# Squaring the keys on ScalarE instead of GpSimd in a cross-attention kernel

**Profile.** One profiled execution on the slowest core, in us unless ns is written; L12 is line 12 of the kernel. 1 busy time (PEld: TensorE's weight loads), 2 busy tenths in 40 slices (PEclk: granted clock), 3 DMA queues, 4 the chain that ended last, 5 costly groups with the idle time before them and its releaser, 6 DMA issues. The chain is left out here.

```text
span 1421.1 us, 42538 instructions
## 1 busy us (share of the span) xinstructions
PE 1320.9 (93%) x16104; PEld 1077.8 (76%) x16104; DVE 1016.6 (72%) x1811; ACT 734.4 (52%) x1335; POOL 630.8 (44%) x554
## 2 busy tenths in 40 slices
PE   6879999999999999999999999999999899974896
PEld 3467888788888878888887888788787677754795
DVE  7847787777777777776777787777767666666764
ACT  2335555555565555565555555555564333334653
POOL 2336454554646454554635454554544312111465
PEclk9989999999999999999999999999999899986999
DMA  7041110210110120111112110210100100006886
GB/s 264 15 169 68 45 32 17 95 30 19 65 51 29 32 90 22 32 40 73 32 31 74 39 32 17 96 32 17 68 27 2 65 1 32 31 36 208 215 186 139
DMA packets 35099, 91.27 MB, mean 64 GB/s; under 512 B 4039, under 2 KB 7626, under 8 KB 33418
## 3 DMA queue, kind: packets, MB, share of 16 engines
q1 hardware_dynamic: 28064, 72.38, 15.3%
q0 software_dynamic: 6432, 16.32, 5.1%
q10 hardware_dynamic: 434, 0.08, 0.0%
HBM read 71.93 MB, written 36.01 MB: 76 GB/s over the span
## 5 line engine op out<-in xcount | busy, mean ns | idle before, releaser
L1101 POOL TENSOR_TENSOR ksq<-kc 128x512 f32<-128x512 f32 x200 | 293.1, 1466 | 409.2 <-DVE kc L1147 405.1
L1010 ACT COPY v_sb<-psum 128x512 f32<-128x512 f32 x192 | 112.6, 587 | 325.8 <-PE psum L106 325.8
L1153 DVE TENSOR_REDUCE kss<-ksq 128x16 f32<-128x512 f32 x200 | 137.2, 686 | 170.9 <-POOL ksq L1101 170.9
L1028 ACT ACTIVATE probs<-psum 128x1024 f32<-128x1024 f32 x208 | 201.2, 1023 | 26.0 <-PE psum L1332 19.1
L1094 POOL TENSOR_TENSOR y_lo<-y_sb,y_hi 128x256 fp32r<-128x256 f32 x190 | 170.6, 898 | 94.1 <-ACT y_hi L983 93.8
L1332 PE MATMUL psum<-qbd,k 64*128 64x128 f32 x3328 | 211.9, 278 | 0.1
L1202 DVE TENSOR_TENSOR total<-total,probs 128x1024 f32<-128x1024 f32 x160 | 204.9, 1281 | 1.4 <-ACT probs L1028 1.2
L1332 PEld LDWEIGHTS psum<-qbd,k 64*128 64x128 f32 x3328 | 193.3, 188 | 14.0 <-issue 6.3
L106 PE MATMUL psum<-wk_hi,y_hi 128*128 128x512 f32 x400 | 176.7, 442 | 14.1 <-issue 8.7
L1147 DVE TENSOR_TENSOR kc<-psum,bk_sb 128x512 f32<-128x512 f32 x200 | 136.7, 684 | 43.0 <-PE psum L106 39.1
L996 ACT ACTIVATE k<-psum,cols_sb 128x512 f32<-128x512 f32 x192 | 150.7, 785 | 21.6 <-PE psum L87 21.6
(11 more groups left out here) (272 smaller groups left out, 2049.8 us busy)
## 6 DMA issues: line engine op xcount, KB each, us to landing
y_sb<-in_y SPq DMA_DIRECT2D x48, 512.0 KB, 3.7
slots_dram<-in_blank SPq DMA_DIRECT2D x9, 2080.0 KB
expert_raw<-in_experts SPq DMA_DIRECT2D x8, 1024.0 KB, 6.9
x_sb<-slots_dram SPq DMA_DIRECT2D x23, 260.0 KB, 3.1
x_sb<-in_x SPq DMA_DIRECT2D x1, 1536.0 KB, 10.2
wq<-in_wq SPq DMA_DIRECT2D x4, 256.0 KB, 5.0
xa_wo<-in_wo SPq DMA_DIRECT2D x1, 1024.0 KB, 12.1
y_tail<-in_y_tail SPq DMA_DIRECT2D x8, 128.0 KB, 21.5
```

Source lines behind the costliest of these rows:

```text
L1028: nc.scalar.activation(probs[:, buf(u), :], psum[:, bank:bank + 2, :].rearrange("p a n -> p (a n)"), ACT.Exp, scale=SCALE).then_inc(s["ex" ...
L1101: nc.gpsimd.tensor_tensor(sq[:, buf(n)], kc[:, buf(n)], kc[:, buf(n)], ALU.mult).then_inc(s["ksq"], 1)
L1153: nc.vector.tensor_reduce(ss[:, buf(n)], head_view(sq[:, buf(n)]), AX_X, ALU.add).then_inc(s["krd"], 1)
```

**Old kernel.**

| quantity | value |
|---|---|
| time, median of 3 runs | 1425.36 us (1422.78 to 1426.85) |
| the profiled execution | 1422.92 us, span 1421.1 us |
| PE busy | 1320.9 us (93%) |
| DVE busy | 1016.6 us (72%) |
| ACT busy | 734.4 us (52%) |
| POOL busy | 630.8 us (44%) |
| squares on POOL, 128x512 | x200, 293.1 us, mean 1466 ns |
| value evictions on ACT, 128x512 | x192, 112.6 us, mean 587 ns |
| span 340 to 600 us (260 us) | PE 256.40, DVE 193.56, ACT 148.59, POOL 133.50 us busy |
| granted TensorE clock in that stretch | 1.00 |

**Reference program.**

```python
def _ln(t, w, b):                      # EPS = 1e-06, over the 32 features of a head
    m = jnp.mean(t, axis=-1, keepdims=True)
    v = jnp.var(t, axis=-1, keepdims=True)
    return (t - m) * jax.lax.rsqrt(v + EPS) * w + b
kv = jnp.concatenate([y_main @ Wk + bk, y_main @ Wv + bv], axis=-1)
kv = kv.reshape(b, s2, H, 2 * HD)      # H = 16, HD = 32
k = _ln(kv[..., :HD], kn_w, kn_b)
v = kv[..., HD:]
ctx = _attn(qT, k.transpose(0, 2, 1, 3), v.transpose(0, 2, 1, 3))
```

**Modification.** ScalarE squares the biased keys of a chunk directly in front of its eviction of the values of the same chunk. GpSimd keeps the low parts of the context (`y_lo`), now in a list of their own. Waits and buffers stay as they were. The same is done in the part ahead of the loop.

```diff
+                def square(i, n):
+                    i, n = at(i, n, PROJ)
+                    act.wait_ge(s["kb"], projected(i, n))
+                    act.wait_ge(s["krd"], projected(i, last_user(n)))
+                    nc.scalar.activation(sq[:, buf(n)], kc[:, buf(n)], ACT.Square).then_inc(s["ksq"], 1)
...
                         for j in range(3):
                             if j < len(project):
+                                square(i, project[j])
                                 v_evac(i, project[j])
                             if j < len(turned):
                                 k_evac(i, turned[j])
...
-                def square(i, n):
-                    i, n = at(i, n, PROJ)
-                    pool.wait_ge(s["kb"], projected(i, n))
-                    pool.wait_ge(s["krd"], projected(i, last_user(n)))
-                    nc.gpsimd.tensor_tensor(sq[:, buf(n)], kc[:, buf(n)], kc[:, buf(n)], ALU.mult).then_inc(s["ksq"], 1)
-
                 def chunks(i, group, room):
-                    project, high = projections(group + 2, room), projections(group + 3, room)
-                    for j in range(3):
-                        if j < len(project):
-                            square(i, project[j])
-                        if j < len(high):
-                            y_low(i, high[j])
+                    for n in projections(group + 3, room):
+                        y_low(i, n)
```

More of the change, by code:

```diff
@@ L969, in _ @@
                     act.sem_inc(s[stage], PROJ)
+                act.sem_inc(s["ksq"], PROJ)
                 act.sem_inc(s["ex"], UNITS)
@@ L1039, in first @@
                 def first(guarded):
+                    square(0, 0)
                     y_high(0, 2)
                     v_evac(0, 0)
+                    square(0, 1)
                     y_high(0, 3)
@@ L1044, in first @@
                     seeds(0, [0, 1])
+                    square(0, 2)
                     v_evac(0, 2)
@@ L1047, in first @@
                     k_evac(0, 0)
+                    square(0, 3)
                     v_evac(0, 3)
@@ L1084, in _ @@
             def _(pool):
-                pool.sem_inc(s["ksq"], PROJ)
                 pool.sem_inc(s["ylo"], PROJ + EARLY)
@@ L1095, in y_low @@
                                             ALU.subtract).then_inc(s["ylo"], 1)
-                def square(i, n):
-                    i, n = at(i, n, PROJ)
-                    pool.wait_ge(s["kb"], projected(i, n))
-                    pool.wait_ge(s["krd"], projected(i, last_user(n)))
-                    nc.gpsimd.tensor_tensor(sq[:, buf(n)], kc[:, buf(n)], kc[:, buf(n)], ALU.mult).then_inc(s["ksq"], 1)
-                def chunks(i, group, room):
-                    project, high = projections(group + 2, room), projections(group + 3, room)
-                    for j in range(3):
-                        if j < len(project):
-                            square(i, project[j])
-                        if j < len(high):
-                            y_low(i, high[j])
-                def first(guarded):
[L1112 to L1119, removed]
+                def chunks(i, group, room):
+                    for n in projections(group + 3, room):
+                        y_low(i, n)
+                def first(guarded):
+                    for n in range(2, 6):
+                        y_low(0, n)
                     chunks(0, 0, GR)
```

**Outcome.** Run time went down by 1.2%.

| | median | range | ratio to before, 95% interval |
|---|---|---|---|
| before | 1425.36 us | 1422.78 to 1426.85 (5 runs, three of them those of the table ahead of the prediction) | |
| after the change | 1407.67 us | 1406.77 to 1409.96 (5 runs) | 0.9881 (0.9866 to 0.9896) |

What follows compares the result with a forecast made beforehand. The prediction took TensorE to set the pace in the cross-attention. Winning 5 to 6 us of its waits for `kn` and about 2 us for `kc`, 7.5 us in all, gave 1418 us, range 1410 to 1427 us.

Steps and rivals of the forecast that it cites:

- The mechanism: Cross-attention: a ScalarE square at 0.59 us cuts VectorE's last-square wait from 1.15 to about 0.65 us; `kn` follows 0.3 to 0.5 us earlier.
- the sum of the path: TensorE's waits in the cross-attention: 5 to 6 us won for `kn` and about 2 us for `kc`, 7.5 us in all.
- about 0.3 us in each of 19 waits: In front of the transposes of the normalised keys `kn`, where TensorE waits 9.6 us: 5 to 6 us won.
- about 2 of the 5.4 us for `kc`: TensorE waits 5.4 us for the biased keys `kc`; about 2 us of that was expected to go.
- mostly issue: TensorE's idle time in the cross-attention beyond 9.6 us for `kn` and 5.4 us for `kc`, put down mostly to issue.
- Most of what VectorE gains stays off the path: VectorE waits 170.9 us for squares before its sums; most of its gain was not expected to shorten the kernel.
- The price on ScalarE: 200 squares, 117 us, on an engine 52% busy; most fit its 325.8 us idle before value evictions, which also wait for VectorE's bias.
- The slack of 1.2 us in front of the next values: Between a value eviction's end, 642.56 us, and the next value projection, 643.76 us: room for a square of 0.59 us.
- The feared path to about 1430 us: Late `kc` delays square and value eviction; TensorE waits for the bank, 0.06 us over 192 chunks, 12 us; slower had chance 0.12.

**Why the prediction was right in direction and wrong in size.**

The forecast was 1418 us, within 1410 to 1427 us, and the kernel took 1407.67 us: the gain was 17.7 us where 7.4 us were expected.

**The main cause.** Before the change VectorE, with its instructions and the time it stood still for GpSimd's squares, was too slow for TensorE in some groups, and TensorE waited for it: for the scaled keys `kn` in front of a transpose, and for the key bias that frees the bank of the projected keys. The faster square took 125 us of waiting and 26 us of instruction time off VectorE, and VectorE was no limit any more. That the squares are only one way to do this was shown directly. With the squares left on GpSimd and VectorE's running sums of the probabilities (`total`) cut to half the columns (160 of them, 1281 to 681 ns each, 96 us less for these additions, and the waits for squares unchanged at 171.2 us; the kernel leaves out half of the row sums) the kernel took 1408.55 us. The same cut on top of the change gave nothing more (1408.73 us). With the squares on VectorE itself, the link from bias to sum as short as on ScalarE but VectorE's list nearly as long as before, it took 1418.75 us.

The sum of VectorE's instructions in the whole kernel and its waits for squares puts most runs in order. That VectorE's list is what counts is read from this order; no trace gives its length against TensorE's group by group.

| kernel | instructions + waits for squares | time |
|---|---|---|
| before | 1016.6 + 170.9 = 1188 us | 1425.36 us |
| squares on VectorE | 1142.0 + 0 = 1142 us | 1418.75 us |
| only the last square of each group moved to ScalarE | 995.5 + 133.4 = 1129 us | 1408.92 us |
| only the other squares moved | 1019.9 + 81.6 = 1102 us | 1409.3 us |
| squares on GpSimd, halved running sums | 915.1 + 171.2 = 1086 us | 1408.55 us |
| after the change | 990.8 + 45.9 = 1037 us | 1407.67 us |

From 1129 us down, nothing to speak of is won.

**The mechanism: right.** The prediction had the square on ScalarE at 0.59 us (measured 0.63), VectorE's wait for a last square at 0.65 us (measured 0.70 instead of 1.15; its own terms, 1.15 less 1.04 plus 0.59, give 0.70 too), `kn` earlier and TensorE's waits for it shorter.

**The step that failed: the sum of the path.** It read "about 0.3 us in each of 19 waits, 5 to 6 us, and about 2 of the 5.4 us for `kc`: 7.5 us in all". Three things went wrong in it, and the first is the largest.

- It priced only waits that the profile names, and called the rest of TensorE's idle time "mostly issue"; from 80 to 1120 us the profile puts 0.2 us of it to that. From one matmul's start to the next, the gain at the transposes of `kn` was 7.3 us and that in front of the key projections 6.3 us, three times the 2 us given to it. The recorded waits at the same places fell by 6.5 and 2.2 us. Matmuls of 0.39 us recorded length start every 0.23 us, so gaps of up to 0.16 us pass for busy time.
- It left out a third place. At the end of each batch TensorE also waits for the running sum `total`. The profile named 2.2 us for it in 6 places. By the start times 3.8 us went. These 3.8 us are no proof of a shorter VectorE list, as the paragraph on GpSimd below shows.
- It took one saving of 0.3 us per wait. The reading that fits the runs is that VectorE works in order, so what each chunk of a group saves adds up to the place where TensorE meets it, until VectorE is ahead. Then more brings nothing. Moving only the last square of each group to ScalarE gave 1408.92 us, moving only the others 1409.3 us, and all of them 1407.67 us.

**"Most of what VectorE gains stays off the path": right.** Of 150.8 us, 134.7 came back as waits for TensorE and for seeds.

**The price on ScalarE: right.** The slack of 1.2 us in front of the next values was enough. ScalarE's load without its use, on the kernel before, cost 2.4 us net (1426.11 us), and in the kernel after, the values lost 2.5 us, nearly all in a single wait of 2.4 us. The feared path to about 1430 us, evictions that come late because the square waits for the bias, was not taken. Evictions do come late with a second square in front of each (1423.26 us): TensorE then lost 3.3 us more than before between keys and values and 4.0 us more at the last values. The 1439.91 us measured with the square behind the value eviction are another path: there the squares were late, and VectorE waited 181.9 us for them.

**Freed GpSimd: its lighter load has no part in the gain, but its timing shows in one place.** GpSimd's instructions collide with VectorE's. A timeline of the kernel before shows a square beside an addition with two operands in on-chip memory, and one apart from it:

```profile
651.02 1.21 DVE L1202 TENSOR_TENSOR total<-total,probs 128x1024 f32<-128x1024 f32 x1
...
651.18 1.95 POOL L1101 TENSOR_TENSOR ksq<-kc 128x512 f32<-128x512 f32 x1 [5.32 <-DVE kc L1147]
...
655.05 1.04 POOL L1101 TENSOR_TENSOR ksq<-kc 128x512 f32<-128x512 f32 x1 [0.23 <-DVE kc L1147]
```

The square that starts beside the addition takes 1.95 us, the other 1.04 us. The Trainium skill, page "SBUF — State Buffer", section "SBUF: two separate sides", describes the port pair that the two engines share as an exclusive lock, held for a whole instruction by whichever starts first, where VectorE reads two operands from SBUF and GpSimd reads SBUF too. The trace agrees: the square ends 0.90 us after the addition, near its 1.04 us alone. But with GpSimd given 200 multiplications of that size to do for nothing, at the same places, the kernel stayed at 1408.88 us, and VectorE's busy time at 992.1 us.

What did collide was `y_lo`, the low parts of the context. In the kernel before it was under way when the last addition to `total` began in 7 of the 16 batches, and TensorE waited for that addition:

```profile
345.25 0.73 POOL L1094 TENSOR_TENSOR y_lo<-y_sb,y_hi 128x256 fp32r<-128x256 f32 x1 [0.40 <-ACT y_hi L983]
...
345.49 1.58 DVE L1202 TENSOR_TENSOR total<-total,probs 128x1024 f32<-128x1024 f32 x1
...
347.12 0.42 PE L1363 MATMUL psum<-total,counted 128*32 128x256 f32 x4 [0.40 <-DVE total L1202]
```

The addition took 1.58 us instead of 1.21 us, and TensorE's step to the sums of `total` 0.77 us instead of 0.20 us; in the seven batches it was 0.51 to 0.77 us. With ScalarE's extra squares added to the kernel before, for nobody's use, `y_hi` and with it `y_lo` came later, every addition took its 1.2 us, and the steps took 3.0 us over all 16 batches instead of 6.8 us, the same as after the change. That kernel was no faster (1426.11 us). So the 3.8 us at `total` go with where `y_lo` falls, and some 0.37 us of each long step is the longer addition itself.

**What stays open.** The length of VectorE's list is not the whole account: adding the next bias ahead of the sum took VectorE's waits for squares to 29.2 us (1039 us with its instructions), and the kernel still took 1414.02 us. A second square on ScalarE left it at 1105 us, and the kernel took 1423.26 us; there the evictions were late too, so the two cannot be told apart. Nor does so coarse a sum explain why 1142 us gave 1418.75 us and 1129 us gave 1408.92 us.

**What to carry to other kernels.**

Where TensorE shows as busy throughout, a second engine can still set its pace by small late deliveries: look at how often that engine waits for TensorE (25 of 200 chunks here before, 148 after), not only at how long TensorE waits for it. The sign is not enough by itself: with a second square on ScalarE it waited at 114 chunks, and nothing was won. To see what TensorE loses, compare the times from one matmul's start to the next. Price such a change by the slack of the whole in-order list, and expect the gains of several savings on it to merge instead of adding up (the two halves of this one brought 15.4 and 15.1 us, the whole 17.7 us). A link to another engine is worth moving for its place in that engine's list as much as for its speed: the same square cost 32 us more behind the eviction than in front of it.

**What the runs showed of the hardware.**

- Gaps between matmuls of up to 0.16 us do not show as idle time. TensorE's busy time fell by 6.4 us (1320.9 to 1314.5) with the same 16104 matmuls.
- A square of 128x512 in float32 from on-chip memory takes 0.63 us on ScalarE, 0.69 us on VectorE, and 1.04 us on GpSimd, or 1.95 us where it starts beside a VectorE addition of two operands.
- VectorE's small refinements of 128x32 took 0.2 to 0.4 us, and 0.6 to 0.7 us where GpSimd's `y_lo` had started before them (45 of the 46 long ones in the kernel before).
- In the last pass after the loop, ScalarE stood still for 3.58 us in front of a square with nothing to wait for in the profile, and TensorE lost 2.4 us by it:

```profile
1023.73 0.63 ACT L1018 ACTIVATE ksq<-kc 128x512 f32<-128x512 f32 x1 [3.58 <-issue]
...
1024.98 0.47 PE L106 MATMUL psum<-wv_hi,y_hi 128*128 128x512 f32 x1 [2.42 <-ACT v_sb L1011]
```

The same square had 3.38 us in front of it with GpSimd's load given back and with halved sums on top of the change, and TensorE lost 2.2 us each time. Its cause was not tested.
